# Scores of the first layer contracted over each head's own 32 rows

## The chip, the cores and the metric

One Trainium2 chip, 8 cores, one program on each. Every core computes its own 128 of the 1024 token rows and repeats for itself what it needs of the rest of its sequence; the cores exchange nothing. The metric is device time in microseconds of the slowest core. The kernel before: median 271.22 us of 3 runs (270.87 to 272.21).

## What is computed

Two layers over x (2 sequences of 512 tokens, 128 features, fp32) and a context of 77 tokens. The reference, cut to what matters here:

```python
# layer 0, twice: self-attention on LN(x), cross-attention from LN(x) to LN(ctx); 16 heads of 8
scores = einsum('bhqd,bhkd->bhqk', q, k) / sqrt(8)
x = x + (softmax(scores) @ v) @ wo + bo
# layer 0, then: x = x + MoE(LN(x)), 8 experts of width 512, the best 2 of each token
# layer 1: LN(x + causal self-attention), LN(x + cross-attention), LN(x + MoE)
```

## The kernel before

All engines walk one list, PLAN, which is written out by hand in ORDER (lines 92 to 126); each engine takes the steps that concern it, in that order, and semaphores join them. So the place of each operation in an engine's queue is fixed, whatever the engines' speeds.

A head has 8 features. For precision each is kept in three parts, so that a head takes 32 rows (R = 32): high part, low part, repeated high part, and rows for the negated row maximum. Four heads (GH = 4) fill the 128 partitions, and there are NG = 4 such groups. q is [128, NG, 512], with four heads stacked in the partitions. To get the scores of one head with a contraction over all 128 partitions, the keys must be zero in the rows of the other three heads. That is k_m, [128, NG, GH, 512]: POOL sets it to zero at the start (line 387, four memsets of 128x2048); DVE writes the projected keys to a staging tile k_st (line 896); and SP moves each head's 32 rows to its slot of k_m by DMA (lines 338 to 347, four DMAs for each pair of groups), after which PE may start on it (k_moved, line 631).

The steps that matter:
- norma, normb, normc: the layer norms on DVE. Ahead of them DVE casts the identity to ident_r (line 828), and PE runs 20 warm-up matmuls (line 554) once this cast is done. Then `turn` transposes the normed tokens on PE, and kproj, qproj, ckproj and vproj project them; ACT and DVE (lines 474 and 890) split the result in parts.
- max a h gp m: scores with the queries in the partitions, one head and 128 queries at a time, 128x512, into one of three PSUM banks (line 632); DVE takes the row maximum (line 933). a is the attention (0 and 1 of layer 0, 2 and 3 of layer 1), h the half of the queries, gp the pair of groups. Attention 0 has 64 of them.
- mcols and mt: DVE packs the maxima (lines 954, 955), PE turns them (655), and DVE adds them to q (964), so that the scores that follow come with the maximum taken off.
- unit: the scores again, with the keys in the partitions. For attention 0 a unit is four matmuls, each 128 keys x 256 queries: two blocks of keys for two heads, j and j + 1, each head into a bank of its own of ps_sc (line 694). ACT takes the exponential of all 128x1024 (line 517). Attention 0 has 32 units.
- av: probabilities times values, 8 matmuls of 32 output columns, four heads in four column groups of TensorE (line 724). An fp32 matmul shows as two records, an fp32r matmul as one.
- wsplit: POOL splits the expert weights (lines 454, 456), fed by SP's DMAs, which come behind the key moves in SP's queue.
- qzero: POOL clears a part of k_m for the queries of layer 1 (line 436).

Of the kernel before, what the change touches and what calls it, by code (L numbers as in the profile page):

```python
# [161 lines left out]
def build(nc, x_in, ctx_in, watt_in, cols_in, rows_in, mask_in, w_in, b2_in, out):  # L162
# [6 lines left out]
    with ctx:  # L169
# [29 lines left out]
        q = [sb("q", [128, NG, S], f32r)] * 4  # L199
        k_st = [sb(f"k_st{i}", [128, 2, S], f32r) for i in range(2)]  # L200
        k_m = sb("k_m", [128, NG, GH, S], f32r)
        k1 = k_m[:, :, 0, :]
        q1_m = k_m[:, :, 1, :].rearrange("p g (j n) -> p g j n", j=GH)
        kc = [sb(f"kc{L}", [128, NG, SP], f32r) for L in range(2)]
# [40 lines left out]
        kcm_ready, mcols_ready = sem("kcm_ready"), sem("mcols_ready")  # L245
        zeros_ready, k_moved = sem("zeros_ready"), [sem("k_moved0"), sem("k_moved1")]
        qzero_ready = sem("qzero_ready")
# [77 lines left out]
        def _(sp):  # L325
# [11 lines left out]
            for s in PLAN:  # L337
                if s[0] == "kproj" and s[1] == 0 and s[3] == 1:

                    gp = s[2]  # L340
                    for kh in range(HALVES):
                        wait_done(sp, ("kproj", 0, gp, kh))
                    sp.wait_ge(zeros_ready, 2 * gp + 2)
                    for j in range(GH):
                        rj = slice(R * j, R * (j + 1))
                        sp.dma_start(k_m[rj, 2 * gp:2 * gp + 2, j, :].bitcast(f32),
                                     k_st[gp][rj, :, :].bitcast(f32)).then_inc(k_moved[gp], 16)
                elif s[0] == "wsplit":
                    e = s[1]
# [25 lines left out]
        def _(pool):  # L375
            chain = [0]

            def link(ins):
# [6 lines left out]
                               pattern=[[-1, 128]], channel_multiplier=1).then_inc(ident_ready, 1)  # L385
            for g in range(NG):
                pool.memset(k_m[:, g, :, :].bitcast(f32), 0.0).then_inc(zeros_ready, 1)
            pool.memset(ctxT[:, :, :], 0.0)
# [16 lines left out]
            for s in PLAN:  # L405
# [26 lines left out]
                elif s[0] == "qzero":  # L432

                    for gp in range(2):
                        pool.wait_ge(wide_written, WIDE["unit", 0, 1, gp, n_units(0) - 1] + 1)
                    pool.memset(k_m[:, :, 1, :].bitcast(f32), 0.0).then_inc(qzero_ready, 1)
                elif s[0] == "ckproj":
# [107 lines left out]
        def _(pe):  # L545
# [9 lines left out]
            for s in PLAN:  # L555
# [63 lines left out]
                elif s[0] == "max":  # L619
# [7 lines left out]
                    if is_self(a):  # L627
                        t, g, j = m // (2 * GH), m // GH % 2, m % GH
                        if a == 0:
                            if m == 0:  # L630
                                pe.wait_ge(k_moved[gp], 16 * GH)
                            pe.matmul(bank[:, :], q[a][:, 2 * gp + g, q0 + t * 128:q0 + (t + 1) * 128],  # L632
                                      k_m[:, 2 * gp + g, j, :], start=True, stop=True).then_inc(bank_written, 1)
                        else:

                            if m == 0:
                                pe.wait_ge(masks_ready, 2)
                            if m % (2 * GH) == 0:
                                wait_done(pe, ("kproj", a, gp, t))
                            ks = slice(t * 256, (t + 1) * 256)  # L640
                            pe.matmul(bank[:, 0:256], ident_r[:, :], mask_r[:, ks], start=True, stop=False)  # L641
                            pe.matmul(bank[:, 0:256], q1_m[:, 2 * gp + g, j, :], k1[:, 2 * gp + g, ks],
                                      start=False, stop=True).then_inc(bank_written, 1)
# [13 lines left out]
                elif s[0] == "unit":  # L657
# [14 lines left out]
                    if a == 2:  # L672

                        for g in range(2):
                            if u == 0:
                                own = mask_r[:, S:S + 128].unsqueeze(1).to_broadcast([128, GH, 128])
                                pe.matmul(sc[:, g, :], ident_r[:, :], own, start=True, stop=False)
                            ins = pe.matmul(sc[:, g, :], k1[:, 2 * gp + g, u * 128:(u + 1) * 128],
                                            q1_m[:, 2 * gp + g, :, :], start=u > 0, stop=True)
# [7 lines left out]
                    for i, (g, kb) in enumerate(blocks):  # L687
                        for jj in range(2):
                            j = 2 * (u % 2) + jj
                            if a == 0:  # L690
                                keys, p = k_m[:, g, j, kb * 128:(kb + 1) * 128], 128
                            else:
                                keys, p = kc_m[a // 2][:, g, j, 0:SE], SE
                            ins = pe.matmul(sc[0:p, jj, i * nq:(i + 1) * nq], keys, q[a][:, g, qs], start=True, stop=True)  # L694
                    ins.then_inc(wide_written, 1)
# [120 lines left out]
        def _(dve):  # L816
# [12 lines left out]
            for s in PLAN:  # L829
# [52 lines left out]
                elif s in SPLIT:  # L882
# [5 lines left out]
                    for n, (c, w, bias, _) in enumerate(split_parts(s)):  # L888
# [4 lines left out]
                        if s[0] == "kproj":  # L893
                            a, gp, kh = s[1:]
                            ks = slice(kh * 256, (kh + 1) * 256)
                            ins = rest(k_st[gp][:, n, ks] if a == 0 else k1[:, 2 * gp + n, ks])
                        elif s[0] == "ckproj":
# [270 lines left out]
```

## Time and profile before

| | us |
|---|---|
| median of the runs | 271.22 |
| span of the profiled execution, slowest core (core 1) | 268.9 |
| spans of the 8 cores | 266.5 to 268.9 |
| PE busy | 220.7 (82%) |
| DVE busy | 170.0 (63%) |
| ACT busy | 130.0 (48%) |
| POOL busy | 44.7 (17%) |

The span runs from the first to the last instruction of a core; the profiled execution's own time is not listed beside it, and the median of the timed runs lies 2.3 us above the span, which is what comes around it. Busy time of matmuls is modelled: successive matmuls overlap in their records, so the distance between starts says more than a duration. PEclk is the TensorE clock that was granted, as a share of 2.4 GHz; 0.50 is 1.2 GHz.

### The profile page before, as it was taken

To read this page: it belongs to the slowest core of one execution; us is meant where nothing else is said; L and a number is where in the kernel's file an instruction comes from. 1 tells how busy PE (TensorE), PEld (TensorE's weight loads), DVE (VectorE), ACT (ScalarE), POOL (GpSimd) and SP (SyncE) were. 2 spreads that over 40 slices of the span, in tenths; PEclk is the share of its full clock that TensorE was granted. 3 is DMA by queue.
4 is the path that set the end of the run, shared out by engine and by line. 5 is a ranking of instruction groups with operands and counts; after the bars stand their busy time and mean duration, and the time that the engine had idled before them with its cause. 6 is when DMAs were issued, how large, how long until landed. Compare 5 with 4: busy or idle time off the path is not lost. (4 is left out here: it accounts for less than half of the span.)

```text
span 268.9 us, 4677 instructions; the slowest of 8 cores (266.5 to 268.9 us)
## 1 busy us (share of the span) xinstructions
PE 220.7 (82%) x1691; PEld 177.0 (66%) x1691; DVE 170.0 (63%) x520; ACT 130.0 (48%) x245; POOL 44.7 (17%) x67
## 2 busy tenths in 40 slices
PE   0389697999999998798999999999699925647791
PEld 0389343757766755476899999999678614427791
DVE  7986999899876297585551346564679153345225
ACT  2019400646677846447955676802146711405950
POOL 8920637550000031001000000000000610001000
PEclk9999955799999999979999999999869965555999
DMA  6910785520000002000110233722000000000000
GB/s 162 271 37 0 162 207 165 155 97 0 4 0 2 0 5 98 0 2 0 49 52 4 73 112 89 203 75 78 1 0 2 2 0 0 0 2 2 0 0 10
DMA packets 7390, 14.26 MB, mean 53 GB/s; under 512 B 883, under 2 KB 1736, under 8 KB 7368
## 3 DMA queue, kind: packets, MB, share of 16 engines
q1 hardware_dynamic: 7368, 13.97, 18.4%
q8 instruction: 13, 0.21, 0.4%
q14 instruction: 9, 0.07, 0.1%
HBM read 12.86 MB, written 0.07 MB: 48 GB/s over the span
## 5 line engine op out<-in xcount | busy, mean ns | idle before, releaser
L517 ACT ACTIVATE P<-ps_sc 128x1024 f32<-128x1024 f32 (+2 forms) x46 | 43.6, 986 | 36.5 <-PE ps_sc L694 36.3
L933 DVE TENSOR_REDUCE m_raw<-ps_ring 128x1 f32<-128x512 f32 (+1 forms) x96 | 52.0, 594 | 5.2 <-PE ps_ring L632 2.7
L527 ACT ACTIVATE P<-ps_sc,cols 128x256 f32<-128x256 f32 (+1 forms) x96 | 33.7, 449 | 22.8 <-PE ps_sc L796 19.4
L809 PE MATMUL ps_ring<-w,P 128*128 128x128 f32 x320 | 38.2, 275 | 0.0
L809 PEld LDWEIGHTS ps_ring<-w,P 128*128 128x128 f32 x320 | 36.9, 192 | 0.2
L632 PE MATMUL ps_ring<-k_m,q 128*128 128x512 f32 x64 | 28.9, 547 | 2.1 <-DMA k_m<-k_st 1.6
L1061 DVE SCALAR_TENSOR_TENSOR x<-ps_ring,comb,x 128x128 f32<-128x128 f32 x39 | 12.2, 347 | 28.9 <-PE ps_ring L809 27.4
L474 ACT ACTIVATE hi_part<-ps_ring,cols 128x256 fp32r<-128x256 f32 (+2 forms) x40 | 18.0, 524 | 20.5 <-PE ps_ring L581 10.0
L632 PEld LDWEIGHTS ps_ring<-k_m,q 128*128 128x128 f32 x64 | 13.7, 226 | 12.4 <-DVE m_raw L933 7.4
L724 PE MATMUL ps_o<-P,v_aug 128*32 128x256 f32 (+1 forms) x384 | 21.5, 349 | 0.2 <-ACT P L517 0.2
L694 PE MATMUL ps_sc<-q,k_m 128*128 128x256 f32 x128 | 21.2, 295 | 0.0
L694 PEld LDWEIGHTS ps_sc<-q,k_m 128*128 128x128 f32 x128 | 18.6, 194 | 3.7 <-ACT P L517 1.1
L794 PE MATMUL ps_sc<-mT_hi,w_hi 128*128 128x256 f32 x64 | 19.2, 301 | 0.1
L443 POOL TENSOR_SCALAR kc_m<-kc,cols 128x312 fp32r<-128x312 f32 x8 | 8.4, 1066 | 64.0 <-DVE kc L890 64.0
L796 PE MATMUL ps_sc<-mT_hi,w_lo 128*128 128x256 f32 x64 | 18.1, 283 | 0.0
L795 PE MATMUL ps_sc<-mT_lo,w_hi 128*128 128x256 f32 x64 | 18.0, 282 | 0.0
L554 PE MATMUL ps_o<-ident 128*128 128x128 f32 x40 | 6.8, 351 | 11.4 <-DVE ident_r L828 11.4
L724 PEld LDWEIGHTS ps_o<-P,v_aug 128*32 128x32 f32 x384 | 9.9, 109 | 7.5 <-issue 2.5
L554 PEld LDWEIGHTS ps_o<-ident 128*128 128x128 f32 x40 | 6.6, 264 | 11.4 <-DVE ident_r L828 11.4
L890 DVE SCALAR_TENSOR_TENSOR q<-ps_ring,cols,hi_part 128x256 fp32r<-128x256 f32 (+1 forms) x18 | 7.3, 449 | 10.4 <-ACT hi_part L474 10.0
L641 PE MATMUL ps_ring<-mask_r,ident_r 128*128 128x256 f32 x32 | 11.6, 379 | 2.4 <-DVE k_m L890 2.4
L890 DVE SCALAR_TENSOR_TENSOR k_m<-ps_ring,cols,hi_part 32x128 fp32r<-32x128 f32 (+1 forms) x24 | 9.1, 392 | 6.1 <-ACT hi_part L474 5.2
(149 smaller groups left out, 392.1 us busy)
## 6 DMA issues: line engine op xcount, KB each, us to landing
w<-in_w SPq DMA_DIRECT2D x24, 256.0 KB, 3.6
watt<-in_watt SPq DMA_DIRECT2D x4, 512.0 KB, 5.0
w_raw<-in_w SPq DMA_DIRECT2D x8, 256.0 KB, 3.5
k_m<-k_st SPq DMA_DIRECT2D x8, 128.0 KB, 2.5
rows<-in_rows SPq DMA_DIRECT2D x1, 896.0 KB, 8.7
watt<-in_watt SPq DMA_DIRECT2D x4, 128.0 KB, 4.7
w_raw<-in_mask SPq DMA_DIRECT2D x2, 256.0 KB, 8.7
x<-in_x SPq DMA_DIRECT2D x1, 256.0 KB, 3.1
```

What stands on the lines that cost most here:

```text
L474: ins = act.activation(hi_part[i % HI_PARTS][:, c:c + w], bank[:, c:c + w], ACT.Identity, bias=col(bias + low[0]), scale=col(low[1]))
L517: act.activation(P[t % PRING][0:p, :, 0:w], ps_sc[t % 2][0:p, :, 0:w], ACT.Exp, scale=float(HD) ** -0.5, **hidden_keys).then_inc(wide_done, 1)
L527: ins = act.activation(dst, src, ACT.Gelu, bias=col(COL_B1 + (L * E + e) * NC + c))
L632: pe.matmul(bank[:, :], q[a][:, 2 * gp + g, q0 + t * 128:q0 + (t + 1) * 128], k_m[:, 2 * gp + g, j, :], start=True, stop=True).then_inc(ba ...
L694: ins = pe.matmul(sc[0:p, jj, i * nq:(i + 1) * nq], keys, q[a][:, g, qs], start=True, stop=True)
L724: ins = pe.matmul(ps_o[R * j:R * (j + 1), 0:nq], vals, pr, start=g == 0 and kb == 0, stop=g == 1 and kb == last)
L794: pe.matmul(dst, w_hi[e][:, m], mT_hi[:, n], start=True, stop=False)
L795: pe.matmul(dst, w_hi[e][:, m], mT_lo[:, n], start=False, stop=False)
L796: ins = pe.matmul(dst, w_lo[e][:, m], mT_hi[:, n], start=False, stop=True)
L809: ins = pe.matmul(bank[:, i * 128:(i + 1) * 128], hidden(P[t % PRING], L, c)[:, i * 128:(i + 1) * 128], w, start=c == 0, stop=c == NC - 1)
L890: return dve.scalar_tensor_tensor(dst, bank[r, c:c + w], cols[r, bias:bias + 1], hi_part[i % HI_PARTS][r, c:c + w].bitcast(f32), ALU.add, ...
L933: dve.tensor_reduce(m_raw[i % 2][:, t, g, j:j + 1], bank[:, 0:S if a == 0 else S // HALVES], AX.X, ALU.max).then_inc(bank_done, 1)
```

## The change

k_m, k_st and the moves between them are gone. The keys lie once, in k, [128, NG, 512], each head in its own 32 partitions, written there by DVE. For attention 0 both score matmuls (max and unit) take only the 32 partitions rj of the head, of q and of k; so do the units of attentions 1 and 3, from kc in place of kc_m (kc_m stays for their maxima). The zeros of k_m and SP's eight DMAs are gone; PE waits for the key projection in place of the moves. q1_m of layer 1 gets a tile of its own, cleared by a memset of the same size as before. The order of steps is the same.

```diff
-        k_st = [sb(f"k_st{i}", [128, 2, S], f32r) for i in range(2)]
-        k_m = sb("k_m", [128, NG, GH, S], f32r)
-        k1 = k_m[:, :, 0, :]
-        q1_m = k_m[:, :, 1, :].rearrange("p g (j n) -> p g j n", j=GH)
+        k = sb("k", [128, NG, S], f32r)
+        q1_m = sb("q1_m", [128, NG, GH, 128], f32r)
...
-                if s[0] == "kproj" and s[1] == 0 and s[3] == 1:
-
-                    gp = s[2]
-                    for kh in range(HALVES):
-                        wait_done(sp, ("kproj", 0, gp, kh))
-                    sp.wait_ge(zeros_ready, 2 * gp + 2)
-                    for j in range(GH):
-                        rj = slice(R * j, R * (j + 1))
-                        sp.dma_start(k_m[rj, 2 * gp:2 * gp + 2, j, :].bitcast(f32),
-                                     k_st[gp][rj, :, :].bitcast(f32)).then_inc(k_moved[gp], 16)
-                elif s[0] == "wsplit":
+                if s[0] == "wsplit":
...
-            for g in range(NG):
-                pool.memset(k_m[:, g, :, :].bitcast(f32), 0.0).then_inc(zeros_ready, 1)
...
-                    for gp in range(2):
-                        pool.wait_ge(wide_written, WIDE["unit", 0, 1, gp, n_units(0) - 1] + 1)
-                    pool.memset(k_m[:, :, 1, :].bitcast(f32), 0.0).then_inc(qzero_ready, 1)
+                    pool.memset(q1_m[:, :, :, :].bitcast(f32), 0.0).then_inc(qzero_ready, 1)
...
                         if a == 0:
+                            rj = slice(R * j, R * (j + 1))
                             if m == 0:
-                                pe.wait_ge(k_moved[gp], 16 * GH)
-                            pe.matmul(bank[:, :], q[a][:, 2 * gp + g, q0 + t * 128:q0 + (t + 1) * 128],
-                                      k_m[:, 2 * gp + g, j, :], start=True, stop=True).then_inc(bank_written, 1)
+                                for kh in range(HALVES):
+                                    wait_done(pe, ("kproj", 0, gp, kh))
+                            pe.matmul(bank[:, :], q[a][rj, 2 * gp + g, q0 + t * 128:q0 + (t + 1) * 128],
+                                      k[rj, 2 * gp + g, :], start=True, stop=True).then_inc(bank_written, 1)
...
                             j = 2 * (u % 2) + jj
+                            rj = slice(R * j, R * (j + 1))
                             if a == 0:
-                                keys, p = k_m[:, g, j, kb * 128:(kb + 1) * 128], 128
+                                keys, p = k[rj, g, kb * 128:(kb + 1) * 128], 128
                             else:
-                                keys, p = kc_m[a // 2][:, g, j, 0:SE], SE
-                            ins = pe.matmul(sc[0:p, jj, i * nq:(i + 1) * nq], keys, q[a][:, g, qs], start=True, stop=True)
+                                keys, p = kc[a // 2][rj, g, 0:SE], SE
+                            ins = pe.matmul(sc[0:p, jj, i * nq:(i + 1) * nq], keys, q[a][rj, g, qs], start=True, stop=True)
...
-                            ins = rest(k_st[gp][:, n, ks] if a == 0 else k1[:, 2 * gp + n, ks])
+                            ins = rest(k[:, 2 * gp + n, ks])
```

Elsewhere k1 becomes k.

## Rows read from the trace of the kernel before

**Rows 1.** The page, part 1: busy time of each engine, share, instructions.

```profile
PE 220.7 (82%) x1691; PEld 177.0 (66%) x1691; DVE 170.0 (63%) x520; ACT 130.0 (48%) x245; POOL 44.7 (17%) x67
```

**Rows 2.** Stages: us, busy time and count of PE, PEld, DVE, ACT, POOL; PEclk, DMA share, GB/s.

```profile
31.20:49.40 18.20, 15.84 (x35) 8.19 (x34) 17.79 (x30) 0.00 (x0) 8.74 (x11) 0.55 0.72 187
49.40:79.40 30.00, 29.58 (x256) 20.68 (x255) 27.11 (x49) 20.25 (x22) 7.46 (x8) 0.99 0.13 43
79.40:96.50 17.10, 17.10 (x180) 12.22 (x182) 8.37 (x33) 14.57 (x20) 0.58 (x1) 1.00 0.01 1
```

**Rows 3.** DVE's timeline, start (start, us, line, operation, idle before): cast, statistics, norm, first maxima.

```profile
1.49 9.88 DVE L828 CAST ident_r<-ident 128x128 fp32r<-128x128 f32 x1 [1.49 <-POOL ident L384]
3.85 7.53 DVE L855 BATCH_NORM_STATS2 stats<-x 128x6 f32<-128x128 f32 x4
...
15.94 0.29 DVE L855 BATCH_NORM_STATS2 stats<-ctx_x 77x6 f32<-77x128 f32 x1
...
16.48 1.11 DVE L879 TENSOR_SCALAR xhat<-x,mv,rstd 128x128 f32<-128x128 f32 x4
...
29.51 1.73 DVE L890 SCALAR_TENSOR_TENSOR q<-ps_ring,cols,hi_part 128x256 fp32r<-128x256 f32 x4
31.28 3.08 DVE L933 TENSOR_REDUCE m_raw<-ps_ring 128x1 f32<-128x512 f32 x5
```

**Rows 4.** POOL's timeline, the start of core 1.

```profile
1.40 7.04 POOL L387 MEMSET k_m<- 128x2048 f32 x4
8.38 0.23 POOL L388 MEMSET ctxT<- 128x156 f32 x1
...
10.77 1.06 POOL L392 MEMSET vc_aug<- 77x512 f32 x2
```

**Rows 5.** PE's timeline: the warm-up, the turn of the tokens, the first maxima.

```profile
11.42 6.83 PE L554 MATMUL ps_o<-ident 128*128 128x128 f32 x40 [11.42 <-DVE ident_r L828]
18.09 0.60 PE L548 MATMUL ps_ring<-ident,xhat 128*128 128x128 f32 x4
...
30.78 1.02 PE L632 MATMUL ps_ring<-k_m,q 128*128 128x512 f32 x3 [1.58 <-DMA k_m<-k_st]
```

**Rows 6.** Line 330: the DMA just behind the context's, issue and landing.

```profile
L330 SPq DMA_DIRECT2D watt<-in_watt x1: 357/357/357, 2.6 to 2.6; - x1
...
DMA to landing us min/median/max: 5.5/5.5/5.5
```

**Rows 7.** PE's timeline at full clock: maximum, unit, maximum, next unit.

```profile
70.28 0.64 PE L694 MATMUL ps_sc<-q,k_m 128*128 128x256 f32 x4
70.75 0.39 PE L632 MATMUL ps_ring<-k_m,q 128*128 128x512 f32 x1
70.98 0.37 PE L694 MATMUL ps_sc<-q,k_m 128*128 128x256 f32 x1
```

**Rows 8.** PE's timeline at full clock: four column groups, and a unit between two av.

```profile
86.33 0.40 PE L724 MATMUL ps_o<-P,v_aug 128*32 128x256 f32 x4
86.66 0.73 PE L694 MATMUL ps_sc<-q,k_m 128*128 128x256 f32 x4
87.33 1.07 PE L724 MATMUL ps_o<-P,v_aug 128*32 128x256 f32 x16
88.33 0.39 PE L694 MATMUL ps_sc<-q,k_m 128*128 128x256 f32 x1
```

**Rows 9.** DVE's waits in the stretch 49.4 to 79.4: sum, times, longest.

```profile
DVE m_raw L933 <- PE ps_ring L632: 2.7, 7, 0.6
```

**Rows 10.** DVE's timeline: the slow steps of mcols.

```profile
45.31 1.26 DVE L955 SCALAR_TENSOR_TENSOR m_cols<-m_raw,m_cols 128x16 fp32r<-128x16 f32 x1
...
57.42 1.09 DVE L954 TENSOR_SCALAR m_cols<-m_raw 128x16 fp32r<-128x16 f32 x1
58.55 0.19 DVE L955 SCALAR_TENSOR_TENSOR m_cols<-m_raw,m_cols 128x16 fp32r<-128x16 f32 x1
```

**Rows 11.** POOL's timeline in the same stretch.

```profile
45.27 1.26 POOL L456 TENSOR_TENSOR w_lo<-w_raw,w_hi 128x512 fp32r<-128x512 f32 x1
```

More of the change, by code:

```diff
@@ L245, in build @@
         kcm_ready, mcols_ready = sem("kcm_ready"), sem("mcols_ready")
-        zeros_ready, k_moved = sem("zeros_ready"), [sem("k_moved0"), sem("k_moved1")]
         qzero_ready = sem("qzero_ready")
@@ L641, in _ @@
                             pe.matmul(bank[:, 0:256], ident_r[:, :], mask_r[:, ks], start=True, stop=False)
-                            pe.matmul(bank[:, 0:256], q1_m[:, 2 * gp + g, j, :], k1[:, 2 * gp + g, ks],
+                            pe.matmul(bank[:, 0:256], q1_m[:, 2 * gp + g, j, :], k[:, 2 * gp + g, ks],
                                       start=False, stop=True).then_inc(bank_written, 1)
@@ L677, in _ @@
                                 pe.matmul(sc[:, g, :], ident_r[:, :], own, start=True, stop=False)
-                            ins = pe.matmul(sc[:, g, :], k1[:, 2 * gp + g, u * 128:(u + 1) * 128],
+                            ins = pe.matmul(sc[:, g, :], k[:, 2 * gp + g, u * 128:(u + 1) * 128],
                                             q1_m[:, 2 * gp + g, :, :], start=u > 0, stop=True)
```

## The prediction, made before the changed kernel was run

> **What bounds the kernel now.** I read the page first [rows 1]: PE is busy 82% of the span, DVE 63%. Such a mean hides that the limit changes, so I then cut the first layer's self-attention into stages [rows 2] and added the start, core 1 throughout. Up to 31.2 us there is a start chain: casts, norm, projections. From 31.2 to 49.4 DVE is busy 17.79 of 18.20 us, with row maxima, at half the TensorE clock (PEclk 0.55): DVE is the bound and PE's time is free. From 49.4 to 79.4 both are close (PE 29.58, DVE 27.11 of 30.00). From 79.4 to 96.5, when the maxima are done, PE is busy all 17.10 us and ACT 14.57.
>
> The start chain is the interesting one. DVE's cast of the identity starts at 1.49 and takes 9.88 us [rows 3], for 128 columns. Four statistics queued behind it from 3.85, when x had landed, end with it. Over the same time POOL runs its memsets back to back: 7.04 us of k_m from 1.40, then the others up to 10.77 + 1.06 = 11.83 [rows 4]. The cast comes through at 11.37, when POOL's stream is at its end. PE starts its warm-up at 11.42, released by that cast, and turns the tokens right behind it at 18.09, though xhat was ready at 17.59 [rows 3, 5]. So the warm-up, and through it POOL's memsets, set the start of everything.
>
> **The zeros go.** k_m's memsets take 8.38 - 1.40 = 6.98 us from the head of POOL's stream [rows 4]. If the cast passes at the same place of the stream, it ends at 4.4; the five memsets that are left end at 11.83 - 6.98 = 4.85, and POOL then waits for itself (the link after line 392), so the cast is through by about 4.9. Warm-up from 4.4 to 4.9, plus 18.09 - 11.42 = 6.67, gives the turn at 11.1 to 11.6: 6.5 to 7.0 us earlier. What could be late next: x landed at 3.85, before the cast. The norm of x needs what it needed behind the cast (xhat 6.2 us after it, so 10.6 to 11.1) [rows 3]. The context sits in front of the last part of that norm on DVE; its DMA lies just ahead of one that was issued at 2.6 and landed 5.5 later, at 8.1 [rows 6], in time for the 15.94 - 6.5 = 9.4 at which DVE would ask [rows 3]. The weights of the first projection have landed by then too. I take 6.7 us. If the cast slipped in at once, the warm-up would be over at 8.3 and the norm would be last: a context at 8.1, 16.48 - 15.94 = 0.5 of statistics, 1.1 of normalizing [rows 3], xhat at 9.8, so 8 us is the upper end.
>
> **The moves go.** PE waits 1.58 us for k_moved before its first maximum at 30.78 [rows 5]. That looks like a gain, but DVE is busy with q until 29.51 + 1.73 = 31.24 and takes the first maximum at 31.28 [rows 3]: the moves were covered by DVE. With them gone PE starts some 0.4 us earlier (its wait for the key projection is met before that for q's), and DVE no earlier: 0, on other cores up to 0.2. Nothing new queues behind PE's wait. SP's queue is free earlier, and the expert weights behind the moves (wsplit) come earlier; POOL then splits them right after kc_m. That matters for one thing: two steps of mcols took 1.26 and 1.09 us, against 0.19 for such a step undisturbed [rows 10], while POOL ran w_lo, the first time 1.26 us from 45.27 [rows 11]. Both lie on DVE's path in its stages. By my count POOL would split from about 25 to 43 instead of 35 to 58, so the later collision (0.9) goes and the earlier one (1.1) may stay. I take 1.0 of 2.0.
>
> **Row groups.** At full clock a unit's four matmuls start within 70.75 - 70.28 = 0.47 us, so 0.118 each, and a maximum takes 0.23 [rows 7]. No row shows a matmul of 32 rows. The nearest is av, with four column groups: four matmuls lie in 0.40 us where one has 0.38, thus start some 7 ns apart, and their 16 records take 88.33 - 87.33 = 1.00 us [rows 8]. If row groups behave so, the heads j and j + 1 of a unit, which write different banks, run together: two rounds in place of four, 0.235 us saved. At the other end they run in line as now: nothing saved, and changes of the array's shape are added. Such changes show: the unit between two av takes 87.33 - 86.66 = 0.67 in place of 0.47 [rows 7, 8], so 0.1 for each of its two changes. They exist already between units and av; new ones come where a transpose or projection stands beside a unit or maximum, some ten in the last stage, 1 us. I take the end with overlap, since av shows that PE pulls independent parts of the array together.
>
> What this is worth depends on the stage. First stage: nothing, DVE is the bound. Second: 20 units save 4.7 us of PE, and DVE waited 2.7 us for PE [rows 9]; I take 2.2 of it. Third: 12 units save 2.8 less 1.0 for the changes; ACT, at 14.57 of 17.10, would be the bound next and caps the gain at 2.5. I take 1.5. In the attentions 1 and 3 units of the same four matmuls lie in chains; with four of them on the path, 4 x 0.235 = 0.9, half of it after shape changes: 0.5. One debit: the maxima at half clock last until units come in densely; a PE that needs less time may be granted the full clock later. I take 0.5.
>
> The page TensorEngine Tiling (Key Properties) of the Trainium skill says that changing the tiling mode drains the engine; the rows bear it out for av, and by it alone the ten new changes are the 1 us above. The page TensorE: Matmul & The Clock Gate (LDWEIGHTS) of the Trainium skill says that a load of 32x128 weights takes as long as one of 128x128, 128 columns over 1.2 GHz, an estimate of 107 ns; if such loads ran in line, a unit would be 0.43 in place of 0.47, which is nearly the second case below. No row here shows loads of different row groups.
>
> **The sum.** 6.7 + 1.0 + 2.2 + 1.5 + 0.5 - 0.5 = 11.4 us. Against the profiled span, 268.9, this gives 257.5; the median of the runs lies 2.3 higher: 271.2 - 11.4 = 259.8. Later stages move as a whole, as their weights are loaded long before.
>
> **The rivals.**
> - Row groups run in line. Then the start, the collision and the changes of shape are left: 6.7 + 1.0 - 0.8 = 6.9, so 264.3. For it: a unit's third matmul is in the row group of its first, and no row shows such overlap. Against: av. 20%.
> - The cast slips in at once and all gains are at their ends: 8.0 + 2.0 + 2.7 + 2.5 + 1.0 = 16.2, so 255.0. 8%.
> - The start doesn't move, as another wait takes the memsets' place (a DMA under the same start-up load), and only the rest comes: 11.4 - 6.7 = 4.7, so 266.5. Against: every input of the norm landed by about 8. 5%.
> - Slower: the clock. In the maxima's stage PE, with gaps, was held at 0.55, and in the next two at 0.99 and 1.00 [rows 2]. If PE, with less to do, is held at half clock through those two as well, it has this to do: 29.6 + 17.1 = 46.7 us now, less 32 x 0.235 = 39.2, twice that at half clock = 78.4, against the 43.0 assumed in the sum: + 35.4, so 295. It decides once a third of that work (11.4 of 35.4) runs at half clock. Against: at half clock PE would have no gaps left, and the trace has such full stretches at full clock (PE 17.10 of 17.10, PEclk 1.00) [rows 2]. 5%.
>
> **How the numbers follow.** Forecast 62%: 256.5 to 262.5, likeliest 259.8. For 8 in 10 I need the forecast and most of the case in line, and half of the one below: 256.0 to 265.0. A measurement of this kernel tells about 0.5% (1.4 us) from no change; all cases but the clock's are faster by more. A mild form of the clock's loss could land within the 0.5%: faster 0.94, same 0.02, slower 0.04.
>
> **What would show it.** The cast ends at 4.4 to 4.9 and the turn of the tokens starts at 11.1 to 11.6. The first maximum on DVE is 6.5 to 7.0 us earlier, not 8. In a unit, matmuls of two heads start some 7 ns apart, the next pair 0.11 later, and the next step on PE starts about 0.24 us after the unit's first; in line it would be 0.47. DVE's waits for line 632's successor fall under 1 us. In the last stage ACT is busier than 90%. PEclk is 1.00 in both later stages. The prediction is wrong if the turn still starts near 18, if units keep 0.47, or if PEclk reads 0.50 where it was 1.00.

## The result, and the profile after

| | before | after |
|---|---|---|
| median of the runs, us | 271.05 (270.36 to 272.21) | 275.71 (273.91 to 276.66) |
| span of the slowest core, us | 268.9 | 274.5 |

The changed kernel is slower, by a ratio of 1.0167 with a 95% interval of [1.0127, 1.0206]. The forecast was 259.8, in a range of 256.0 to 265.0, and slower had a chance of 0.04.

The page of after, part 1 (as [rows 1]), is of core 2:

```profile
PE 230.4 (84%) x1691; PEld 172.0 (63%) x1691; DVE 159.7 (58%) x520; ACT 129.8 (47%) x245; POOL 37.6 (14%) x63
```

PE has as many matmuls as before and is busy 9.7 us longer. The clock says why. This is the page's line of the granted TensorE clock, 40 equal slices of the span, in tenths; first the kernel before, then after:

```profile
PEclk9999955799999999979999999999869965555999
```

```profile
PEclk9998555575569995555799999999979975555999
```

A slice is 6.7 us before and 6.9 us after. Before, the clock is at half for one long stretch in the first half of the span, from 33 us for 17.1 us, with the first maxima (a short fall of 3.4 us follows at 115). After, it is at half in nearly all slices from 27 to 82 us and again from 103 to 130. The fall near the end, past 215 us, both kernels have. Spans and mean clocks of two cores of after, which stand for two groups (cores 1, 3 and 7 at 266 us, the other five at 272 to 274.5):

```profile
core 1: 266.1 us, clock 0.832
core 2: 274.5 us, clock 0.788
```

The stages of after, first core 1, then core 2, in the columns of [rows 2] and over the same stretches (everything comes earlier now, so they hold other work):

```profile
31.20:49.40 18.20, 17.05 (x74) 9.61 (x73) 16.16 (x29) 5.13 (x6) 12.51 (x13) 0.50 0.49 145
49.40:79.40 30.00, 28.48 (x309) 15.54 (x309) 24.70 (x62) 22.71 (x26) 0.73 (x1) 0.92 0.01 2
...
96.00:127.00 31.00, 28.05 (x157) 17.71 (x149) 16.13 (x67) 13.86 (x25) 0.72 (x1) 0.58 0.03 9
```

```profile
31.20:49.40 18.20, 16.29 (x70) 9.19 (x72) 16.18 (x27) 4.87 (x5) 11.77 (x12) 0.50 0.44 138
49.40:79.40 30.00, 28.25 (x216) 13.93 (x211) 20.63 (x40) 15.52 (x17) 0.00 (x0) 0.56 0.01 1
79.40:96.50 17.10, 16.95 (x190) 9.67 (x190) 9.30 (x36) 14.55 (x19) 0.73 (x1) 0.99 0.01 1
...
104.00:135.00 31.00, 28.30 (x152) 17.95 (x147) 16.31 (x68) 13.35 (x23) 0.72 (x1) 0.51 0.02 8
```

Core 2 spends 49.4 to 79.4 at PEclk 0.56, where before had 0.99 [rows 2], and PE is nonetheless busy 28.25 of 30.00 us. Both cores then spend some 30 us behind attention 0, where attention 1 lies, at 0.51 and 0.58; the same stage of before (105.3 to 136 on its core 1) had 0.94.

To say what that costs I cut the span at four marks that each trace has on DVE: the first maximum, the end of the last maximum of attention 0, the first maximum of attention 1, the end. Before, core 1 (the first mark, 31.28, is in [rows 3]):

```profile
77.81 0.68 DVE L933 TENSOR_REDUCE m_raw<-ps_ring 128x1 f32<-128x512 f32 x1
...
95.26 0.47 DVE L938 TENSOR_REDUCE m_raw<-ps_ring 128x4 f32<-128x308 f32 x1
```

After, core 1, then core 2:

```profile
24.52 3.07 DVE L918 TENSOR_REDUCE m_raw<-ps_ring 128x1 f32<-128x512 f32 x5
...
69.37 1.28 DVE L918 TENSOR_REDUCE m_raw<-ps_ring 128x1 f32<-128x512 f32 x2
...
85.92 0.47 DVE L923 TENSOR_REDUCE m_raw<-ps_ring 128x4 f32<-128x308 f32 x1
```

```profile
24.19 1.28 DVE L918 TENSOR_REDUCE m_raw<-ps_ring 128x1 f32<-128x512 f32 x2
...
75.51 1.89 DVE L918 TENSOR_REDUCE m_raw<-ps_ring 128x1 f32<-128x512 f32 x3 [1.67 <-PE ps_ring L616]
...
94.02 0.47 DVE L923 TENSOR_REDUCE m_raw<-ps_ring 128x4 f32<-128x308 f32 x1
```

| stretch, us | before, core 1 | after, core 1 | after, core 2 |
|---|---|---|---|
| start to the first maximum | 31.28 | 24.52 (-6.8) | 24.19 (-7.1) |
| to the end of the last maximum of attention 0 | 47.21 | 46.13 (-1.1) | 53.21 (+6.0) |
| to the first maximum of attention 1 | 16.77 | 15.27 (-1.5) | 16.62 (-0.1) |
| to the end of the span | 173.6 | 180.2 (+6.6) | 180.5 (+6.9) |
| sum | 268.9 | 266.1 (-2.8) | 274.5 (+5.7) |

The other cores give the same picture. The first maximum comes at 23.8 to 24.7 us on the eight cores of after (31.0 to 32.2 before), and the last stretch takes 178.2 to 180.5 (172.0 to 173.6 before). The stretch to the last maximum takes 46.1 to 46.4 on cores 1, 3 and 7, and 52.1 to 53.2 on the other five (46.0 to 48.0 before). So the start is won on every core, the last 180 us lose some 6 to 8 on every core, and the stage of maxima and units between them is held on three cores and lost on five. The slowest core counts.

### The profile page after: what moved, and what is told of

Same layout as the page of the kernel before. It is cut to its first block and busy times, and to the rows that moved or that the text cites. A ratio compares the mean times of both kernels' runs of the same rounds, so it can differ in the third digit from the quotient of the medians.

```text
span 274.5 us, 4666 instructions; the slowest of 8 cores (266.1 to 274.5 us)
## 1 busy us (share of the span) xinstructions
PE 230.4 (84%) x1691; PEld 172.0 (63%) x1691; DVE 159.7 (58%) x520; ACT 129.8 (47%) x245; POOL 37.6 (14%) x63
## 5 line engine op out<-in xcount | busy, mean ns | idle before, releaser
L509 ACT ACTIVATE P<-ps_sc,cols 128x256 f32<-128x256 f32 (+1 forms) x96 | 33.6, 447 | 24.7 <-PE ps_sc L781 21.2
L794 PE MATMUL ps_ring<-w,P 128*128 128x128 f32 x320 | 38.2, 276 | 0.0
L616 PE MATMUL ps_ring<-k,q 32*128 32x512 f32 x64 | 32.6, 726 | 3.1 <-issue 1.3
L1046 DVE SCALAR_TENSOR_TENSOR x<-ps_ring,comb,x 128x128 f32<-128x128 f32 x39 | 12.2, 347 | 28.9 <-PE ps_ring L794 27.3
L709 PE MATMUL ps_o<-P,v_aug 128*32 128x256 f32 (+1 forms) x384 | 28.0, 427 | 0.2 <-ACT P L499 0.2
L616 PEld LDWEIGHTS ps_ring<-k,q 32*128 32x128 f32 x64 | 14.5, 270 | 18.6 <-DVE m_raw L918 11.3
L779 PE MATMUL ps_sc<-mT_hi,w_hi 128*128 128x256 f32 x64 | 20.0, 312 | 0.0
L679 PE MATMUL ps_sc<-q,k 32*128 32x256 f32 x128 | 18.5, 411 | 0.2
L709 PEld LDWEIGHTS ps_o<-P,v_aug 128*32 128x32 f32 x384 | 11.4, 125 | 10.7 <-issue 6.7
L679 PEld LDWEIGHTS ps_sc<-q,k 32*128 32x128 f32 x128 | 12.1, 260 | 4.1 <-ACT P L499 1.8
L959 DVE RECIPROCAL rden<-ps_ring 128x16 f32<-128x16 f32 (+1 forms) x12 | 2.9, 239 | 19.9 <-PE ps_ring L717 19.9
L875 DVE SCALAR_TENSOR_TENSOR q<-ps_ring,cols,hi_part 128x256 fp32r<-128x256 f32 (+1 forms) x18 | 7.3, 449 | 11.8 <-ACT hi_part L456 11.4
L625 PE MATMUL ps_ring<-mask_r,ident_r 128*128 128x256 f32 x32 | 11.4, 372 | 3.0 <-DVE k L875 2.3
L779 PEld LDWEIGHTS ps_sc<-mT_hi,w_hi 128*128 128x128 f32 x64 | 12.8, 200 | 0.1
L780 PEld LDWEIGHTS ps_sc<-mT_lo,w_hi 128*128 128x128 f32 x64 | 12.8, 200 | 0.1
## 6 DMA issues: line engine op xcount, KB each, us to landing
w<-in_w SPq DMA_DIRECT2D x24, 256.0 KB, 2.9
w_raw<-in_w SPq DMA_DIRECT2D x8, 256.0 KB, 3.4
w_raw<-in_mask SPq DMA_DIRECT2D x2, 256.0 KB, 9.5
x<-in_x SPq DMA_DIRECT2D x1, 256.0 KB, 2.7
```

Of the source, the lines that this page charges most:

```text
L509: ins = act.activation(dst, src, ACT.Gelu, bias=col(COL_B1 + (L * E + e) * NC + c))
L616: pe.matmul(bank[:, :], q[a][rj, 2 * gp + g, q0 + t * 128:q0 + (t + 1) * 128], k[rj, 2 * gp + g, :], start=True, stop=True).then_inc(bank_ ...
L709: ins = pe.matmul(ps_o[R * j:R * (j + 1), 0:nq], vals, pr, start=g == 0 and kb == 0, stop=g == 1 and kb == last)
L779: pe.matmul(dst, w_hi[e][:, m], mT_hi[:, n], start=True, stop=False)
L780: pe.matmul(dst, w_hi[e][:, m], mT_lo[:, n], start=False, stop=False)
L794: ins = pe.matmul(bank[:, i * 128:(i + 1) * 128], hidden(P[t % PRING], L, c)[:, i * 128:(i + 1) * 128], w, start=c == 0, stop=c == NC - 1)
```

## The experiments

Medians of before, on the same chips, lay between 270.9 and 271.2. All kernels "with the earlier start" are before with this edit:

```diff
-            for g in range(NG):
-                pool.memset(k_m[:, g, :, :].bitcast(f32), 0.0).then_inc(zeros_ready, 1)
...
+            for g in range(NG):
+                act.activation(k_m[:, g, :, :].rearrange("p j n -> p (j n)"),
+                               col(COL_DESC).to_broadcast([128, GH * S]), ACT.Identity,
+                               scale=0.0).then_inc(zeros_ready, 1)
```

### The two parts of the change, each alone

The edit above, alone: ACT, which is idle there, writes the zeros; all matmuls keep 128 rows, and the masked copy and its moves stay.

> The kernel before, with one change: ACT, idle at the start, writes the zeros of k_m (4 activations with scale 0) in place of POOL's memsets. All matmuls keep 128 rows and masked keys, and the moves stay. Theory A (matmuls of 32 rows don't earn the full clock, whatever their density) and theory B (row groups overlap, PE gets gaps, and the gaps cost the clock) both say: the turn of the tokens at about 11.1 us as in the changed kernel, clock of the cores 0.89 to 0.92, time 271.05 - 7 = 264. Theory C (the earlier start itself puts the clock's falls elsewhere) says: half clock through the units here too, time 270 or more.

264.25 us, ratio 0.9743 [0.9697, 0.9789]. PE and ACT at the start of core 1:

```profile
4.44 7.43 PE L556 MATMUL ps_o<-ident 128*128 128x128 f32 x40 [4.44 <-DVE ident_r L830]
11.71 0.60 PE L550 MATMUL ps_ring<-ident,xhat 128*128 128x128 f32 x4
```

```profile
4.62 7.29 ACT L463 ACTIVATE k_m<-cols 128x2048 fp32r<-128x2048 f32 x4
```

The first maximum on DVE:

```profile
24.94 1.29 DVE L935 TENSOR_REDUCE m_raw<-ps_ring 128x1 f32<-128x512 f32 x2
```

The start comes 6.4 us earlier than [rows 5] and all of it arrives at the end: behind the first maximum (24.94) this core needs 235.8 us, where before needs 268.9 - 31.28 = 237.6. Taking the memsets out of POOL's stream is enough to move the start. And 128-row matmuls keep their clock when the start moves: the half clock that begins with the first maxima, at 26.0 to 27.2 us, lasts 17.1 us on all eight cores, as on core 1 before, and then PE is busy 44.00 of 44.00 us at PEclk 1.00 up to 88 us.

Then the other part: before, with the 32-row slices for the maxima and for all units, and POOL's memsets and the moves as they were.

```diff
-                            pe.matmul(bank[:, :], q[a][:, 2 * gp + g, q0 + t * 128:q0 + (t + 1) * 128],
-                                      k_m[:, 2 * gp + g, j, :], start=True, stop=True).then_inc(bank_written, 1)
+                            pe.matmul(bank[:, :], q[a][rj, 2 * gp + g, q0 + t * 128:q0 + (t + 1) * 128],
+                                      k_m[rj, 2 * gp + g, j, :], start=True, stop=True).then_inc(bank_written, 1)
...
+                                keys, p = k_m[rj, g, j, kb * 128:(kb + 1) * 128], 128
```

> The kernel before with the row slices alone: k_m, its memsets on POOL and the moves stay, but the maxima of attention 0 and all units take only the head's 32 rows of q and of k_m or kc_m. Theories A and B: no start gain, all of the loss, so the changed kernel's 275.7 + 7 = 282.7, clock about 0.80. Theory C: the clock stays near 0.90 and the time near 271 less some us for the overlap, 266 to 270.

283.19, ratio 1.0456 [1.042, 1.0493]. The two parts add up: 271.1 - 6.8 + 12.1 = 276.4, against 275.7 for the change. So the row slices alone cost 12 us.

### Which attention's units cost what

The changed kernel, with the 12 units of attentions 1 and 3 back on the masked keys and 128 rows:

```diff
-                                keys, p = kc[a // 2][rj, g, 0:SE], SE
+                                rj = slice(0, 128)
+                                keys, p = kc_m[a // 2][:, g, j, 0:SE], SE
```

> The changed kernel, but the units of attentions 1 and 3 read the masked keys kc_m with all 128 rows again, as before the change; attention 0 keeps its row groups. On the earlier start with full rows everywhere, giving these 12 units their row groups cost 6.1 us (270.4 against 264.25) and brought half clock at about 98 to 130. Theory A (32-row matmuls themselves don't earn the full clock, so each part that uses them answers for its own stretch): the half clock from about 104 to 134 of the changed kernel goes or shrinks, and the time is 269 to 272. Rival (the fall at 104 is a late result of the first layer's 32-row stages, whatever the cross units are): the same half clock stays, and the time is 275 to 276.

268.83 (267.65 to 271.15), ratio 0.993 [0.9893, 0.9968]: 6.9 us less than the change, from 12 units. Core 1, stretches as in [rows 2], this kernel first, then the change as it is:

```profile
90.00:105.00 15.00, 12.04 (x103) 7.95 (x104) 10.67 (x44) 7.61 (x12) 0.72 (x1) 1.00 0.16 45
105.00:120.00 15.00, 12.53 (x101) 7.26 (x100) 11.21 (x43) 8.79 (x16) 0.72 (x1) 1.00 0.00 1
```

```profile
90.00:105.00 15.00, 12.25 (x78) 7.15 (x78) 8.19 (x37) 7.17 (x11) 0.72 (x1) 0.66 0.15 45
105.00:120.00 15.00, 13.26 (x81) 7.40 (x77) 10.44 (x40) 6.17 (x10) 0.67 (x1) 0.61 0.00 1
```

PE gets through 204 matmuls in 30 us in place of 159, and PEclk is 1.00. The rival is out: the half clock behind attention 0 comes with the slices of the cross-attention units themselves. Whether it is the 32 rows that do it here, or the gaps on PE that their overlap opens, these two runs don't separate.

The mirror image: the earlier start, 128 rows everywhere but in those 12 units.

> e_start with 32 rows for the units of attentions 1 and 3 alone (12 units). In the changed kernel the clock also stood at half from about 104 to 134 us, where these units and the start of the experts lie. If they are its cause: 266 to 268 and half clock there. If they are not, that fall follows from what came before, and this kernel gives 263.5 to 264.5 with the clock of e_start, 0.90.

270.36 (269.46 to 272.26), ratio 0.9985 [0.996, 1.0011], which is 6.1 over the 264.25 of the same kernel without the slices. What is left of the loss, 268.83 - 264.25 = 4.6 us, is attention 0's.

### Is it the gaps, or the 32 rows?

The changed kernel, but all heads take rows 0 to 31, so that no two score matmuls run side by side and PE has more to do in line. The scores of heads 1 to 3 of each four are not computed in it.

```diff
-                            rj = slice(R * j, R * (j + 1))
+                            rj = slice(0, R)
```

> The changed kernel, but each head takes rows 0 to 31 of q and k (head 0's), so that the scores of the other heads are not computed; count, sizes and order of all instructions are the same. Matmuls of one row group must follow each other, so that nothing overlaps and PE streams as long as with 128 rows, while only 32 rows work. Theory A: half clock as in the changed kernel or for longer, and as a unit then takes some 0.85 to 0.95 us instead of 0.44, slower than it: 278 to 295, clock 0.80 or less. Theory B: no overlap, no new gaps, so the clock of before (0.90) and the time of e_start, 264.

304.75 (300.06 to 305.65). Stretches of core 5, the slowest (303.0 us; the others end at 291.7 to 297.8):

```profile
60.00:75.00 15.00, 15.00 (x75) 9.93 (x68) 7.57 (x14) 5.50 (x6) 0.00 (x0) 0.50 0.00 0
75.00:90.00 15.00, 15.00 (x73) 10.28 (x72) 7.64 (x13) 6.04 (x6) 0.00 (x0) 0.50 0.01 2
```

and PE's timeline in it:

```profile
61.24 1.05 PE L679 MATMUL ps_sc<-q,k 32*128 32x256 f32 x4
62.09 1.05 PE L616 MATMUL ps_ring<-k,q 32*128 32x512 f32 x2
62.95 1.05 PE L679 MATMUL ps_sc<-q,k 32*128 32x256 f32 x4
```

A unit takes 62.09 - 61.24 = 0.85 us: four times 256 columns at 1.2 GHz, 0.213 each, with nothing between them. PE has no idle time in 30 us and the clock stays at half. In [rows 2] PE did the same steps in line at 0.99 (29.58 of 30.00 us busy) and at 1.00 (17.10 of 17.10); the difference is the rows of the score matmuls. On the eight cores the half clock that begins at 24.6 to 27.3 us lasts 71.7 to 92.2 us, and from 44 us on PE has no gap in it. So gaps on PE aren't needed for the loss, and the argument of my forecast ("at half clock PE would have no gaps left") falls. The slices put off the full clock and don't rule it out: on core 5 it comes back at 117.8 us, with the last unit of attention 0 still to come (121.7).

The page TensorE: Matmul & The Clock Gate (Why this matters for your kernels) of the Trainium skill advises, for contractions under 128 rows, slices of 32 partitions that run side by side. The traces bear out that they do run side by side (a unit takes 0.23 us in place of 0.47, below), and in this kernel the clock takes back more than the overlap gives (e_rows_only: 12 us slower).

### Half the rows, and one kind of matmul at a time

All three have the earlier start. First, slices of 64 rows for the maxima and units of attention 0 (`slice(64 * (R * j // 64), 64 * (R * j // 64) + 64)` for `rj`):

> e_start with 64 rows (the half of the array in which the head lies, keys masked within it) for the maxima and units of attention 0; attentions 1 and 3 keep 128 rows. The two heads of a unit lie in one half, so nothing overlaps within a unit. Theory A: between the two kernels, clock 0.84 to 0.89 and time 265 to 272, if it goes by rows. Theory B: little overlap, clock of before, 263 to 265.

265.65 (265.25 to 267.68), ratio 0.9825 [0.9767, 0.9882]. With attention 0 alone changed, the clock falls by degrees. In the profiled executions the cores are at 0.898 to 0.913 with 128 rows (264.25 us), 0.866 to 0.881 with 64, 0.838 to 0.874 with 32 (268.83, above). The half clock that begins with the first maxima lasts 17.1 us with 128 rows and 27.3 to 30.7 with 64. With 32 it lasts 23.9 to 30.7, and four of the eight cores then fall a second time, for 10.2 to 20.5. The times with 128 and 64 rows are only 1.4 us apart and their intervals overlap; it is the clock that shows this step.

Then 32 rows for the maxima alone, and for the units of attention 0 alone:

> e_start with 32 rows for the 64 maxima of attention 0 alone; the units keep 128 rows. The theory left standing, A, says that the rows at work count towards the clock. If each part costs by its streaming time (64 x 0.213 = 13.6 us of maxima, 32 x 0.43 = 13.7 us of units), the loss of the changed kernel against e_start, 275.7 - 264.25 = 11.5, splits about evenly, with some for the cross-attention: here 268 to 270, clock 0.85 to 0.88. If instead it needs both together (half the stream at 128 rows holds the clock), 263 to 265 and clock 0.90.

289.19 (276.32 to 290.59).

> e_start with 32 rows for the 32 units of attention 0 alone; the maxima and the other attentions keep 128 rows. By A with an even split: 267 to 270, clock 0.85 to 0.88; by the form that needs both: 261 to 264, as the units' overlap then pays in the last stage, clock 0.90.

275.51 (269.71 to 279.08). Both medians lie over what was expected (268 to 270 and 267 to 270), and in both kernels the cores part ways. With the maxima alone, three of the four executions have one core at 287 to 288 us, a different one each time, and seven at 267 to 274; in the fourth (276.32) all eight end at 266 to 273. With the units alone, four of the five executions have two cores at 272 to 277 us and six at 264 to 267; in the fifth (269.71) all eight end at 264 to 267. The stretch of the core at 287.3, with the maxima alone:

```profile
60.00:75.00 15.00, 15.00 (x65) 8.10 (x64) 7.50 (x13) 5.74 (x7) 0.00 (x0) 0.50 0.00 0
```

PE is full, at half clock: on this core for 71.7 us on end, on the others for 27 to 38, against 17.1 in e_start. So slices in one kind of matmul alone are enough to put off the full clock. But the clock is not all that these two kernels pay: a matmul of 32 rows between matmuls of 128 changes the array's shape, which it didn't where maxima and units had the same rows. Core 1 of e_max_rows, at full clock:

```profile
64.54 0.50 PE L635 MATMUL ps_ring<-k_m,q 32*128 32x512 f32 x2
64.97 0.74 PE L697 MATMUL ps_sc<-q,k_m 128*128 128x256 f32 x4
65.64 0.50 PE L635 MATMUL ps_ring<-k_m,q 32*128 32x512 f32 x1
```

From the maxima to the unit it is 0.43 us, where one maximum takes 0.23, and from the unit to the next maximum 0.67 in place of 0.47 [rows 7]: 0.2 us at each change. How much of the times of these two kernels is this and how much the clock was not separated.

### Does the clock at entry decide?

In e_start the clock is at half while the first maxima run, where PE waits for DVE. Two kernels fill those gaps with matmuls of 128 rows that nothing reads, one or two behind each of the first 21 maxima:

```diff
+                            if RING[s] < RING["max", 0, 0, 0, 15]:
+                                pe.matmul(ps_o[:, 0:256], ident_r[:, :], k_m[:, 2, 0, 0:256], start=True, stop=True)
```

> The kernel with the earlier start and full rows everywhere (264.25), and one filler matmul of 128 rows, 128x256, into the bank ps_o behind each maximum until maximum 15 of the first group; nothing reads it. It asks whether PE's idle share in the maxima's stage alone holds the clock at half there. If it does, the granted clock in 24 to 43 us rises above the 0.58 of the kernel without filler; DVE bounds the stage, so the gain is at most 1 to 2 us, at the entry to the interleaved stage: 262 to 264. If the clock doesn't rise, PE at half clock needs 0.43 + 0.21 = 0.64 a maximum against DVE's 0.6, and the time is 264 to 267.

> As the run with one filler matmul, with two of them behind each maximum, so that PE streams 128-row matmuls without gaps from the first maximum on. If dense 128-row work brings the full clock early, PEclk in 24 to 43 is well over 0.58 and the time is 262 to 265. If the clock stays at half, PE is the bound at 0.85 a maximum and the time is 267 to 272 for some 20 to 30 maxima.

263.83 (ratio 0.9736) and 264.51 (0.9763): no gain over 264.25, though the clock does come. Core 2, from 24 to 43 us: e_start, then two fillers:

```profile
24.00:43.00 19.00, 17.55 (x40) 9.66 (x41) 18.02 (x32) 1.03 (x1) 10.93 (x12) 0.56 0.73 192
```

```profile
24.00:43.00 19.00, 14.40 (x74) 11.25 (x75) 17.77 (x33) 0.98 (x2) 12.35 (x13) 1.00 0.69 187
```

DVE takes 32 or 33 steps in both: it is the bound, as read from [rows 2], and the clock is free to be low there. The last run has the clock at full through the first maxima, and the row groups of 32 in the units of attention 0 alone.

> The earlier start, full rows for the maxima, the two filler matmuls behind each maximum of the first stage (with them PEclk read 0.95 to 1.00 there, and 264.5 in time), and the row groups of 32 rows for the units of attention 0 alone. Without the fillers this edit gave 275.5 with stragglers, best 269.7, and its units were entered at half clock. If what cost time is only the clock at entry, the full clock now holds through 43 to 90 and the overlap pays: 128 matmuls fewer in line, at most 4.7 us, of which the stage with maxima still on DVE keeps some: 261 to 264. If 32-row matmuls themselves pull the clock down wherever they are a large share, the clock falls again during 43 to 90 on at least some cores, and the time is 267 to 277.

275.35 (275.01 to 276.01), ratio 1.0175 [1.0129, 1.0221]. Two of its cores in one execution:

```profile
core 2: 273.2 us, clock 0.875
...
core 5: 258.7 us, clock 0.931
```

Core 5:

```profile
24.00:43.00 19.00, 16.12 (x86) 11.96 (x84) 18.02 (x32) 2.01 (x2) 11.18 (x13) 1.00 0.66 189
43.00:60.00 17.00, 17.00 (x140) 8.88 (x142) 15.44 (x29) 10.90 (x13) 4.65 (x5) 1.00 0.20 60
```

Core 2:

```profile
24.00:43.00 19.00, 15.79 (x78) 12.03 (x78) 17.59 (x32) 0.55 (x1) 11.99 (x13) 0.95 0.66 194
43.00:60.00 17.00, 17.00 (x78) 8.32 (x76) 9.84 (x17) 6.62 (x7) 5.17 (x6) 0.50 0.18 63
```

Same program, same work on PE, PE busy all 17 us on both. On core 5 the clock stays at 1.00. On core 2 it is at half from 40.9 us for 30.7 us, and PE gets through 78 matmuls where the other gets through 140. Of the eight cores, 3 and 5 kept the clock.

The units of 32 rows didn't bring this fall. PE on core 2:

```profile
40.33 0.51 PE L661 MATMUL ps_ring<-ident_r,m_cols 128*128 128x128 f32 x4 [1.10 <-DVE m_cols L964]
...
41.62 0.80 PE L703 MATMUL ps_sc<-q,k_m 32*128 32x256 f32 x4
```

The fillers have ended by then, PE waits 1.10 us for mcols, and the clock falls 0.7 us ahead of the first unit. The two kernels with fillers and units of 128 rows fall at the same place, at 38.2 to 41.5 us, on twelve of their sixteen cores; there the full clock is back after 3.4 us, on two of them after 6.8. With units of 32 rows it takes 10.2 to 30.7 us to come back, on the six cores that fall. Cores 3 and 5 met the units at full clock and kept it to the end of the attention. So in this kernel the state at the entry decides, and what the slices change is how long the way back takes. The changed kernel shows that a full clock can also be lost inside the stage: five of its cores fall again after 3.4 us at full (below).

Cores 3 and 5 also show what the overlap of attention 0's units brings here: 260.9 and 258.7 us, against 258.8 to 261.7 for the cores with the same fillers and no row groups, so at most some 3 us and perhaps nothing. In this kernel too the array changes its shape between maxima and units.

### More work of 128 rows among the slices

The changed kernel, with a full-array matmul of 128x256 ahead of every maximum and unit of attention 0, into the bank that they then overwrite:

```diff
+                            pe.matmul(bank[:, 0:256], ident_r[:, :], k[:, 2 * gp + g, 0:256], start=True, stop=True)
```

> The changed kernel with more work: ahead of each maximum and each unit of attention 0 a matmul of 128 rows x 256 columns (identity times keys) into the same bank, overwritten by the real one. That is 96 matmuls, 96 x 0.11 = 10.6 us of PE at full clock, 21 at half, and nothing of the result needs them. A (full-row work earns the clock): faster than the changed kernel in spite of it, 264 to 271, clock 0.87 or more, at full clock from the middle of the maxima's stage on. If the clock goes only by what the real matmuls are, or by PE's density, which was already near 1: slower than the changed kernel, 280 to 290.

353.34 (347.07 to 353.95), far outside what either side of the expectation gave. PE's timeline, core 5:

```profile
59.65 0.79 PE L617 MATMUL ps_ring<-k,q 32*128 32x512 f32 x1
60.38 0.58 PE L616 MATMUL ps_ring<-k,ident_r 128*128 128x256 f32 x1
60.89 0.79 PE L617 MATMUL ps_ring<-k,q 32*128 32x512 f32 x1
```

From a 128x256 matmul to the next step is 0.51 us, where 256 columns at 1.2 GHz take 0.213; from a maximum to the next 0.73, where 512 take 0.427. Each of these changes of the array's shape costs 0.3 us at half clock, whether the two matmuls write the same bank (the first) or not (the second), and there are two for each maximum and unit. The page TensorEngine Tiling (Array Packing), Key Properties, of the Trainium skill says that a change of tiling mode drains the engine; the trace agrees. So the run settles nothing on what wins back the clock: PE streams only about half of the time in it.

## Why the prediction was wrong

Step by step, in its order.

**The zeros: right.** Forecast 6.7 us to the first maximum, 6.8 and 7.1 measured. DVE and PE of after, core 2:

```profile
1.49 2.89 DVE L813 CAST ident_r<-ident 128x128 fp32r<-128x128 f32 x1 [1.49 <-POOL ident L371]
...
9.36 0.29 DVE L840 BATCH_NORM_STATS2 stats<-ctx_x 77x6 f32<-77x128 f32 x1 [1.94 <-DMA ctx_x<-in_ctx]
```

```profile
4.43 6.48 PE L536 MATMUL ps_o<-ident 128*128 128x128 f32 x40 [4.43 <-DVE ident_r L813]
11.07 0.66 PE L530 MATMUL ps_ring<-ident,xhat 128*128 128x128 f32 x4 [0.16 <-DVE xhat L864]
```

The cast ends at 4.38 (forecast 4.4 to 4.9) and the turn starts at 11.07 (11.1 to 11.6). The context's landing was under-estimated on this core: at 8.1 in the forecast, 9.36 here (on core 1 it had landed by 7.45). That cost nothing, by luck: the statistics ahead of it were done sooner, so that DVE waited 1.94 us for it, and the norm and the warm-up ended within 0.16 us of each other.

**The moves: right.** PE's first maximum waits for DVE's q instead (core 1: it starts at 23.83, the DVE step at 24.52), worth nothing, as forecast.

**The collision: within its bounds.** Taken was 1.0 of 2.0. Before, core 1 had all of the 2.0; on the other seven cores the same steps lost 0.1 to 1.1. On core 1 all eight steps of mcols in attention 0 take 0.19 or less: 2.0. On core 2 one of them meets POOL's w_lo again, at 38.14 for 1.23 us: 1.0.

**The row groups: the overlap is real, and more of it than forecast.** Core 1 of after, at full clock:

```profile
62.90 0.50 PE L616 MATMUL ps_ring<-k,q 32*128 32x512 f32 x1
62.91 0.50 PE L679 MATMUL ps_sc<-q,k 32*128 32x256 f32 x4
63.50 0.49 PE L616 MATMUL ps_ring<-k,q 32*128 32x512 f32 x1
...
83.48 0.51 PE L679 MATMUL ps_sc<-q,k 32*128 32x256 f32 x8
83.93 1.07 PE L709 MATMUL ps_o<-P,v_aug 128*32 128x256 f32 x16
```

Two units take 83.93 - 83.48 = 0.45 us, so 0.23 each (forecast 0.24), and a maximum and a unit of other heads even start together. The third stage gave 1.5 on core 1, the term to the tenth, with ACT busy 13.82 of its 15.27 us as forecast (over 90%). The second was over-sized: with maxima every 0.60 us (63.50 - 62.90) DVE is the bound, not PE, and the 1.1 won in the stretch up to the last maximum is less than the 2.0 of mcols alone; the half clock at its entry lasted longer (27.3 us from 26.6 in place of 17.1 from 32.9). DVE's waits for PE behind 43 us, which were to fall under 1 us, came to 2.3 on core 1 and 8.3 on core 2.

**The clock: the step that failed.** The debit was 0.5 us, and the rival that had it as a mechanism got 5%. It said that PE "with less to do" would be held at half, and I held against it that a full PE is at full clock. Both put the cause into the gaps alone. The run with all heads in rows 0 to 31, in which PE is full from 44 us on and the half clock lasts 71.7 to 92.2 us (by core), shows that matmuls over 32 rows don't bring the clock back as the same columns over 128 rows do.

On core 2 the stretch to the last maximum was to gain 2.7 (1.0 + 2.2 - 0.5) and lost 6.0, which is 8.7 us worse. Core 1 misses 2.6 of them too: it gained 1.1, although mcols gave it 2.0 and not 1.0. These 2.6 are the over-sized second stage and the longer half clock at the entry. The other 6.1 are core 2's own: its half clock at the entry lasts to 55.9 (core 1: 53.9), and the clock falls a second time at 59.3, for 20.5 us, which core 1 doesn't have. This fall also took the third stage's 1.5 down to 0.1.

Gaps on PE go with that second fall. On each of the five cores that fell again, the full clock had lasted 3.4 us, and PE was busy 2.8 to 3.0 of them (on core 2 it waits 0.54 us for DVE there); on cores 1, 3 and 7, which kept it, PE was busy 3.2 of the first 3.4. (In the kernel with only attention 0 sliced, two cores kept the clock with 3.0.) So PE with less to do, the rival's mechanism, may have a part in the changed kernel; no run separates it there. What the rival lacked is that slices put off the full clock on a full PE too.

**The cross units: the same error, in a place I hadn't looked at.** A gain of 0.5 was forecast; 6.6 and 6.9 us were lost on cores 1 and 2, and some 6 to 8 on all. I had put the danger only into the two later stages of attention 0, though these units carry the same slices into chains where PE has gaps already (13.26 of 15.00 us busy, above).

The sum, measured on core 2, is - 7.1 + 6.0 - 0.1 + 6.9 = + 5.7, against - 11.4. The rival's condition, over 11.4 us lost to the clock, was met only with the cross units counted in: 6.1 in the second stage, 1.4 in the third and 6.9 + 0.5 behind them make 14.9, and the longer half clock at the entry, in the 2.6 above, comes on top. Its price of 35.4 was for both stages at half throughout.

Open: what in a 32-row matmul counts less; the records show the clock, not what it is granted for. Open too is how much of the loss in the changed kernel, in the second fall and in the cross units, is the 32 rows' and how much the gaps' that their overlap opens. And it stays open why one core falls and its neighbour doesn't in the same execution. That it changes from one execution to the next speaks against a fixed property of a core.

## What to carry to other kernels

Before cutting a contraction to the rows that carry data, price the clock: read PEclk over every stretch in which the new matmuls are a large share, and try the slices there alone, since the overlap may be perfect (0.23 us a unit in place of 0.47) and the stage slower. A matmul that is padded with zeros to 128 rows is not waste where it is what keeps TensorE at 2.4 GHz. Slicing only one of two kinds of matmul that alternate also pays for the changes of shape. Split such a change: here the part with no risk, the zeros out of POOL's stream, is 2.6% faster alone (264.25 us, better than both kernels), and with the rest of it on top the kernel is 1.7% slower.

## What the hardware showed

- A full PE at half clock: 15.00 of 15.00 us busy at PEclk 0.50, stretch after stretch, with score matmuls over 32 rows, all in one row group (304.75 us in all).
- A graded effect: the mean clock of the cores is 0.898 to 0.913 with 128 rows, 0.866 to 0.881 with 64 and 0.838 to 0.874 with 32 (264.25, 265.65 and 268.83 us).
- Two outcomes of one program: cores at 258.7 and 273.2 us in one execution, apart in whether the clock fell at 41 us, just ahead of the first 32-row unit. With 128-row units such a fall lasted 3.4 to 6.8 us, with 32-row units 10.2 to 30.7. Where a kernel sits near this edge, its time is that of the unluckiest of eight cores.
- A change of the array's shape costs up to 0.3 us at half clock (e_ballast), and 0.1 [rows 8] to 0.2 us (e_max_rows) at full clock.
- A maximum (512 columns) and a unit (4 x 256) in other row groups start within 0.01 us of each other.
